# The place of ScalarE's copy of ys and of its rounding of z among the messages' ReLUs

### What is the reference?

```python
h = relu(layernorm(x))
q, k = einsum('c,bcn->bn', wq, h), einsum('c,bcn->bn', wk, h)
att = softmax(leaky_relu(q[:, None, :] + k[:, :, None]), axis=-1)
agg = einsum('bcn,bmn->bcm', h, att)
x = x + relu(einsum('oc,bcm->bom', adj, agg) + bm)          # the messages, msg

h = relu(layernorm(x))
z_l, z_g, v = h @ W_lang.T, h @ W_grav.T, h @ W_V.T
A_l = relu(cosine(z_l, z_l)) * not_eye                       # needs z_l z_l^T
A_g = exp(-squared_distance(z_g, z_g) / (2 sigma^2)) * not_eye   # needs z_g z_g^T
K = w * rows_to_one(A_l * adj) + (1 - w) * rows_to_one(A_g * adj)
x = x + (K @ v) @ W_O.T
```

### What was edited?

In turns 1 and 2 `copy_y(0)` is written ahead of the messages' two ReLUs; it stood behind them. In turn 3 `z_high(1, 0)`, a rounding and a halving, stood behind both ReLUs; the rounding is now written ahead of them and the halving between them. In turn 3 `copy_y(0)` stays behind the ReLUs, and turn 4, which has no messages, keeps its order. The other engines' programs are the same.

```diff
+                def z_round(w, h):
                     act.wait_ge(z_ready[w][h], b_count)
-                    nc.scalar.activation(z_hi[:, w, rows, :],
+                    nc.scalar.activation(z_hi[:, w, 2 * h:2 * h + 2, :],
                                          bank[:, 4 + 2 * w + h, :].rearrange("p (t c) -> p t c", t=2),
                                          ACT.Copy).then_inc(z_hi_made[w][h], 1)
+                def z_halved(w, h):
+                    rows = slice(2 * h, 2 * h + 2)
                     act.wait_ge(z_hi_made[w][h], b_count)
                     nc.scalar.activation(z_half[:, w, rows, :], z_hi[:, w, rows, :].bitcast(F32), ACT.Copy,
                                          scale=0.5).then_inc(z_half_made[w][h], 1)
+                def z_high(w, h):
+                    z_round(w, h)
+                    z_halved(w, h)
...
                     if t < 2:
                         inverse_rows()
+                    if t == LAST_A:
+                        z_round(1, 0)
+                    elif has_b:
+                        copy_y(0)
                     for ct in range(CT):
                         act.wait_ge(msg_scaled[ct], a_count)
                         nc.scalar.activation(msg[:, ct, :], msg[:, ct, :], ACT.Relu,
                                              bias=bm_col[:, ct:ct + 1]).then_inc(msg_made[ct], 1)
+                        if t == LAST_A and ct == 0:
+                            z_halved(1, 0)
...
-                if t == LAST_A:
-                    z_high(1, 0)
-                if has_b:
+                if t >= LAST_A and has_b:
                     copy_y(0)
                 if has_b:
                     copy_y(1)
```

More of the change, by code:

```diff
@@ L524, in features_high @@
                                          ACT.Copy).then_inc(ah_hi_made[h], 1)
-                def z_high(w, h):
-                    rows = slice(2 * h, 2 * h + 2)
+                def z_round(w, h):
                     act.wait_ge(z_ready[w][h], b_count)
-                    nc.scalar.activation(z_hi[:, w, rows, :],
+                    nc.scalar.activation(z_hi[:, w, 2 * h:2 * h + 2, :],
                                          bank[:, 4 + 2 * w + h, :].rearrange("p (t c) -> p t c", t=2),
                                          ACT.Copy).then_inc(z_hi_made[w][h], 1)
+                def z_halved(w, h):
+                    rows = slice(2 * h, 2 * h + 2)
                     act.wait_ge(z_hi_made[w][h], b_count)
```

### What did one profiled run look like?

One profiled execution on the slowest core, in us unless ns is written; L12 is line 12 of the kernel. 1 busy time (PEld: TensorE's weight loads), 2 busy tenths in 40 slices (PEclk: granted clock), 3 DMA queues, 4 the chain that ended last, 5 costly groups with the idle time before them and its releaser, 6 DMA issues.

```text
span 170.2 us, 2873 instructions; the slowest of 8 cores (166.9 to 170.2 us)
## 1 busy us (share of the span) xinstructions
PE 162.0 (95%) x1076; PEld 146.3 (86%) x1076; DVE 141.9 (83%) x371; ACT 85.5 (50%) x149; POOL 22.2 (13%) x40
## 2 busy tenths in 40 slices
PE   6679999999999899999999999999999999999993
PEld 6578788899998888999889889998898899997862
DVE  1486999789999999999999879969978997328983
ACT  3196746986987414363871426455135344441510
POOL 1300608132040013003000130000000400002000
PEclk9987999999999999999999999999999999999999
DMA  5797530340000030000003000000030000000015
GB/s 136 207 310 271 139 113 2 116 192 6 0 0 0 4 123 0 0 4 2 0 0 123 4 0 0 4 0 0 0 123 6 0 0 0 4 0 0 0 62 185
DMA packets 3324, 9.08 MB, mean 53 GB/s; under 512 B 496, under 2 KB 752, under 8 KB 3312
## 3 DMA queue, kind: packets, MB, share of 16 engines
q1 hardware_dynamic: 3168, 8.91, 15.9%
q10 hardware_dynamic: 144, 0.00, 0.0%
HBM read 6.82 MB, written 2.10 MB: 52 GB/s over the span
## 4 chain that ended last, share of the span: by engine, by line
PE 59%; DVE 28%; ACT 5%; DMA 4%; issue 2%; SPq 0%; POOL 0%; DVEq 0%
PE bank L249 12%; PE bank L251 12%; PE bank L250 12%; PE bank L1091 8%; DMA inv_sum<-in_adj_t 4%; DVE z_lo L244 3%; PE bank L1270 3%; DVE att_lo L244 3%; ACT msg L648 2%; DVE att L909 2%; DVE msg L889 2%; PE bank L1247 2%; PE bank L1213 2%; PE bank L1248 2%; DVE x L775 2%
## 5 line engine op out<-in xcount | busy, mean ns | idle before, releaser
L249 PE MATMUL bank<-ht_hi,w_lo 128*128 128x256 f32 x120 | 34.0, 283 | 0.0
L250 PE MATMUL bank<-ht_lo,w_hi 128*128 128x256 f32 x120 | 33.4, 278 | 0.0
L251 PE MATMUL bank<-ht_hi,w_hi 128*128 128x256 f32 x120 | 33.4, 278 | 0.0
L249 PEld LDWEIGHTS bank<-ht_hi,w_lo 128*128 128x128 f32 x120 | 22.6, 189 | 0.2
L251 PEld LDWEIGHTS bank<-ht_hi,w_hi 128*128 128x128 f32 x120 | 22.6, 188 | 0.0
L250 PEld LDWEIGHTS bank<-ht_lo,w_hi 128*128 128x128 f32 x120 | 22.6, 188 | 0.0
L1213 PE MATMUL bank<-z_hi,z_lo 128*128 128x256 f32 x64 | 15.6, 284 | 0.2 <-DVE z_lo L244 0.2
L1214 PE MATMUL bank<-z_half,z_hi 128*128 128x256 f32 x64 | 15.5, 283 | 0.0
L244 DVE TENSOR_TENSOR z_lo<-bank,z_hi 128x512 fp32r<-128x512 f32 x16 | 10.9, 684 | 4.5 <-ACT z_hi L530 4.5
L249 PE MATMUL bank<-wvo_hi,ht_lo 128*128 128x512 f32 x32 | 13.5, 423 | 0.0
L390 POOL TENSOR_TENSOR rstd<-var,minus_half 128x2 f32<-128x2 f32 x7 | 5.2, 743 | 63.7 <-DVE var L1024 63.5
(11 more groups left out here) (201 smaller groups left out, 415.9 us busy)
## 6 DMA issues: line engine op xcount, KB each, us to landing
xs<-in_x SPq DMA_DIRECT2D x3, 512.0 KB, 5.3
y_gram<-in_w_fold SPq DMA_DIRECT2D x2, 512.0 KB, 8.7
y_gram<-in_w_lang_t SPq DMA_DIRECT2D x2, 512.0 KB, 4.3
out_x<-x SPq DMA_DIRECT2D x2, 512.0 KB, 2.6
out_x<-x SPq DMA_DIRECT2D x3, 256.0 KB, 2.2
xs<-in_x SPq DMA_DIRECT2D x2, 256.0 KB, 2.9
lang_grav<-in_w_fold SPq DMA_DIRECT2D x1, 512.0 KB, 10.6
x<-in_w_fold SPq DMA_DIRECT2D x1, 512.0 KB, 11.5
```

The costliest lines, as they stand in the source:

```text
L249: nc.tensor.matmul(dst, lhs_lo, rhs_hi, start=(begins and n == 0), stop=False)
L250: nc.tensor.matmul(dst, lhs_hi, rhs_lo, start=False, stop=False)
L251: last = nc.tensor.matmul(dst, lhs_hi, rhs_hi, start=False, stop=(ends and n == len(pairs) - 1))
```

### How fast was the old version?

| | before |
|---|---|
| time, median of 3 runs | 170.54 us (170.26 to 170.74) |
| the profiled execution's own time | 172.28 us |
| its span on the slowest core (all cores 166.9 to 170.2) | 170.2 us |
| TensorE matmul busy | 162.0 us, 95% |
| VectorE busy | 141.9 us, 83% |
| ScalarE busy | 85.5 us, 50% |
| chain that ended last | PE 59%, DVE 28%, ACT 5%, DMA 4%, issue 2% |

### Did it help?

New time over old: 0.9933, so faster.

| | before | after |
|---|---|---|
| time, median of 20 runs each, same chip | 170.74 us | 169.69 us |
| ratio, 95% interval | | 0.9933 (0.9917 to 0.995) |
| span of the profiled execution, slowest core | 170.2 us | 167.3 us |
| span, median of the eight cores | 167.95 us | 166.25 us |
| chain that ended last: PE, DVE | 59%, 28% | 81%, 9% |

The kernel is faster by 0.67%, which of 170.74 us is 1.14 us (0.85 to 1.42); the two medians differ by 1.05 us. The ratios and their intervals leave out the few executions that ran at a lower granted clock on some cores (189.8 us in one of the kernel after). The two spans of the slowest cores differ by 2.9 us, more than the change gives: core 4 of the kernel before, with a mean granted clock of 0.990, reached its ys product of turn 1 at 55.16 us, where the median of its eight cores was 52.89 us.

A forecast was written before the change was run, and what follows sets the result against it. TensorE was taken to set the pace, busy for 95% of the span. The gains of turns 1 to 3, 0.6 + 0.1 + 0.35 = 1.05 us, against 170.54 us gave 169.5 us, range 168.8 to 170.3.

The forecast's parts named there:

- Turn 1, the stall: Behind turn 1's ys product: TensorE no longer idles for ScalarE's copy; transposes start at about 59.0 instead of 59.72, 0.7 us.
- Turn 1, what comes back: Early in turn 2: two short waits of TensorE for VectorE, which has 0.24 us idle to give; 0.6 us kept.
- Turn 2: At turn 2's ys product: TensorE arrives only some 0.1 us before the copy ends, so 0.1 us is won.
- Turn 2, the ReLUs: ScalarE in turn 2: the copy pushes the ReLUs back by up to 0.6 us; VectorE's 1.09 us idle takes that up.
- Turn 3: In turn 3's ys product: z_lo starts some 1.1 us earlier, TensorE's matmul distance falls from 0.47 to 0.12, 0.35 us.
- The way to a slower kernel: Turns 2 and 3: ReLUs 0.6 us later each delay layer norm and transposes; about 171.2 us, chance of slower 0.05.

### Why was the prediction right, and where its terms were off?

The kernel became 1.14 us faster (ratio 0.9933, 0.9917 to 0.995), where the prediction had 1.05 us. The main cause is that TensorE no longer stands still at three places, one in each of turns 1 to 3, where it waited for an instruction of ScalarE that was ready to run but stood behind the messages' ReLUs (in turn 3 through VectorE's low part of z, `z_lo`, which needs ScalarE's rounding). The three stretches from the ys product to the transposes of ys shrank from 4.55 to 3.82 us, from 4.13 to 3.83 us and from 4.25 to 3.84 us, 1.44 us together. Of that 0.28 us was given back at the start of turn 2 and 0.11 us was won in small parts behind them. With the copy of turn 1 moved alone, the way from the first ys product to that of turn 4 shortened by 0.47 us, with that of turn 2 alone by 0.31 us, and with turn 3's rounding alone by 0.46 us: 1.24 us for the three, 1.27 us for the whole change.

- Turn 1, the stall. Predicted 0.7 us from the transposes following the matmuls at their pitch, 0.12 us from one start to the next; it was 0.73 us. The sixteen matmuls that the copy needs were finished 1.9 us ahead of the second half, not over two; nothing hung on that. Predicted that the ReLUs move by at most 0.05 us; they didn't move against the scaling (0.73 us behind it in both kernels).
- Turn 1, what comes back. Predicted 0.1 us, in two short waits of TensorE for VectorE early in turn 2; it was 0.28 us, in one. That TensorE would wait for VectorE there was right; the size, too small by 0.18 us, and the row that it was judged by were not. The prediction let VectorE give 0.24 us, its idle time ahead of the second low part of the mixed nodes. But the features of turn 2 wait for the first low part, which starts 10.9 us behind the ys product in both kernels. It had been ready 0.48 us sooner than TensorE needed it, and TensorE came 0.77 us earlier. So the features began 0.66 us behind the transposes of `cols` instead of 0.36. With eight small operations of VectorE (0.95 us) moved out of turn 1, the wait went and the stretch fell from 24.14 to 23.85 us.
- Turn 2. Predicted 0.1 us; it was 0.30 us, the term with the largest relative error. The predicted 0.1 us is about the idle time that the profile shows, 0.15 us, and the loss is larger. A matmul of 256 columns is shown 0.28 us long but the next one starts 0.12 us behind it, so the idle time begins 0.16 us after the next could have started. The loss is the distance from start to start less the pitch, here 0.44 - 0.12 = 0.32 us. The timeline of TensorE in the kernel before, turn 2:

```profile
94.58 0.28 PE L1214 MATMUL bank<-z_half,z_hi 128*128 128x256 f32 x1
95.02 0.30 PE L1091 MATMUL bank<-ident,y_gram 128*128 128x128 f32 x1 [0.15 <-ACT y_gram L547]
```

- Turn 2, the ReLUs. Predicted up to 0.6 us later, and taken up by 1.09 us of idle time of VectorE; they came 0.44 us later, and that idle time shrank to 0.37 us. The stretch behind stayed at 7.28 us.
- Turn 3. Predicted 0.35 us; it was 0.41 us. The gap closed from 0.47 to 0.12 us, which is the 0.35 us, and the next matmul followed after 0.12 instead of 0.19 us. A further 0.06 us lies behind that, most of it at the transposes of the normalised nodes, which follow the earlier layer norm. The low part of z started 1.14 us earlier against the scaling (1.44 instead of 2.58 us), and the ReLUs 0.57 and 1.08 us later, near the 1.1, 0.6 and 1.2 us of the prediction.
- The way to a slower kernel, through ReLUs that hold up the layer norm, didn't come about. In turn 3 VectorE used the time for the low part, and in turn 2 it waited 0.69 us instead of 0.26 ahead of the residual, and the way of TensorE behind stayed as long.

Turn by turn the prediction kept 0.6, 0.1 and 0.35 us, and the stretches show 0.49, 0.31 and 0.47 us. Turn 1 was put 0.11 us too high, the other two 0.21 and 0.12 us too low; part of this cancelled, and the sum, 1.05 us, is 0.22 us below the 1.27 us of the stretches. The interval of the whole time, 0.85 to 1.42 us, holds both.

The Trainium skill, "PSUM — Partial Sum Buffer", section "Engine vs sequencer instructions", says that the queues of ScalarE and VectorE are strictly first in, first out. This case agrees: the first half of the ys product of turn 1 was finished at 57.22 us (its sixteenth matmul starts at 56.94 us and is 0.28 us long), yet its copy ran at 59.00 us, at the end of the two ReLUs, 57.76 to 59.10 us, though ScalarE stood idle until 57.76 us. The Trainium skill, "TensorE: Matmul & The Clock Gate", section "Step-by-step: what each phase is for", says that the drain of one matmul overlaps the fill of the next, so that they follow each other faster than one takes. The trace agrees: 0.28 us for one, 0.12 us from one to the next.

### What carries over to other kernels?

On an engine with an in-order queue, write first what the bounding engine waits for, and look at when its input is ready: here a 0.6 us copy ready 1.8 us earlier stood behind two ReLUs whose reader had time to spare. Size a stall of TensorE from start to start less the pitch of its matmuls, not by the idle time in the row, which was short by 0.16 to 0.17 us each time. Then look for the next wait of the same engine: what it gains is kept only up to the time by which the next thing that it waits for is ready ahead of need, 0.48 us in turn 1. The idle time of the feeding engine, 0.24 us, isn't that number.

### What did the runs show that was not expected?

The work of these kernels repeats to a few hundredths of a microsecond, with one exception. In the kernel before, and also with the copy of turn 1 alone and with that of turn 2 alone, two of the eight cores take 12.73 us and not 12.47 from the transposes of `cols` in turn 3 to the ys product of turn 4. In the kernel before these are cores 2 and 4: there 60 matmuls of 256 columns follow one another at 0.118 us instead of 0.113. None of the 24 cores of the three kernels with turn 3's rounding moved shows it. Whether that is a further gain of the change isn't shown, and the medians leave it out.

Otherwise the executions differ at their ends. In the kernel with turn 3's rounding alone, the last addition of VectorE starts 19.03 us behind the ys product of turn 4 on core 1 and 19.01 us behind it on core 4. But the span ends 22.38 us behind it on core 1 and 21.79 us on core 4. The difference lies in the landing of the last stores. The DMA issues from 164 us on, first core 1, then core 4 (KB each, median us from issue to landing):

```profile
out_x<-x SPq DMA_DIRECT2D x1, 256.0 KB, 2.7
out_x<-x SPq DMA_DIRECT2D x2, 128.0 KB, 2.6
```

```profile
out_x<-x SPq DMA_DIRECT2D x1, 256.0 KB, 2.1
out_x<-x SPq DMA_DIRECT2D x2, 128.0 KB, 2.0
```

The 0.6 us fits this, and it is as large as half of the whole change. With VectorE's small scalars moved, all eight cores end late, 21.99 to 22.34 us behind that ys product. What makes a store land later on one core was not tried. At the other end, the ys product of turn 1 began at 52.89 us in the median of the kernel before, and at 55.16 us on its core 4. The same is seen with turn 3's rounding alone, where core 2, also with a mean granted clock of 0.990, began it at 55.51 us and the median was 53.36 us. Core 4 of the kernel before by stretches (us, busy time of each engine with its instructions, granted clock, DMA share, GB/s):

```profile
0.00:10.00 10.00, 5.88 (x39) 5.64 (x40) 3.88 (x12) 3.56 (x6) 2.13 (x11) 1.00 0.70 188
10.00:20.00 10.00, 9.82 (x49) 8.27 (x48) 8.23 (x18) 7.21 (x15) 2.57 (x2) 0.83 0.77 258
20.00:30.00 10.00, 10.00 (x50) 8.26 (x51) 9.72 (x18) 6.33 (x10) 4.09 (x5) 1.00 0.18 55
```

The granted clock was 0.83 of full between 10 and 20 us and 1.00 ahead of and behind it, that is at the lower of its two levels, 1.2 GHz, for a third of that time; TensorE was busy for 5.88 of the 10 us before. In 10 us this costs at most (1 - 0.83) x 10 = 1.7 us of the 2.27 us by which that core came to the ys product behind the median. The rest lies in a later start of the work on that core, whose first product of the features begins at 9.39 us where the median is 8.58 us. All of this lies ahead of the first instruction that the change moves.
